# Attention with an adjacency bias on one core: setup laid out over seven periods, part of the key splits on GpSimd, high products of weighing first

**Trace summary.** The page is one execution under the profiler, slowest core; times in us unless marked ns, Lnnn a source line. Parts: engine busy times, 40 slices in busy tenths (PEclk is TensorE's granted clock), DMA queues, the critical chain, the costliest instruction groups (busy, mean ns, idle before and its releaser), DMA issues.

```text
span 743.1 us, 14680 instructions
## 1 busy us (share of the span) xinstructions
PE 697.4 (94%) x4799; PEld 475.5 (64%) x4799; DVE 605.8 (82%) x1297; ACT 436.0 (59%) x732; POOL 416.3 (56%) x421
## 2 busy tenths in 40 slices
PE   5769997999999999999999999999999999999988
PEld 4445442667666666766666666666667666666767
DVE  4879977679788887879787879797887889787896
ACT  3879464465656566465756565656565475756530
POOL 1655400556565647375655656565637475665567
PEclk8799999999999999999999999999999999999999
DMA  8369649798988878888889888788887898887472
GB/s 264 118 196 260 176 136 268 226 216 234 234 231 248 218 217 234 225 228 234 238 221 249 228 238 233 230 225 237 234 223 220 229 237 239 230 222 196 121 184 69
DMA packets 93244, 161.06 MB, mean 217 GB/s; under 512 B 20976, under 2 KB 41840, under 8 KB 93168
## 3 DMA queue, kind: packets, MB, share of 16 engines
q1 hardware_dynamic: 68432, 126.41, 61.9%
q10 hardware_dynamic: 24736, 33.72, 17.3%
HBM read 80.35 MB, written 8.39 MB: 119 GB/s over the span
## 4 chain that ended last, share of the span: by engine, by line
PE 52%; issue 10%; DMA 7%; DVE 5%; POOL 5%; SPq 5%; ACTq 3%; ACT 2%; DVEq 0%; POOLq 0%
PE bank L1386 29%; PE bank L1447 23%; DMA g_pair<-g_scratch 4%; SPq L406 3%; DMA out_y<-xy 3%; ACTq L738 3%; DVE rows L1066 2%; POOL wT L598 2%; DVE rows L1039 1%; SPq L358 1%; DVE top L1075 1%; ACT wT L756 1%; POOL a_op L584 1%; ACT rows L727 0%; POOL xy L605 0%
## 5 line engine op out<-in xcount | busy, mean ns | idle before, releaser
L1386 PE MATMUL bank<-v_sb,wT 128*128 128x256 f16 x2796 | 344.0, 273 | 12.1 <-POOL wT L598 11.4
L598 POOL TENSOR_TENSOR wT<-xT,wT 128x512 f16<-128x512 f32 x233 | 267.6, 1168 | 136.2 <-ACT wT L756 133.2
L1447 PE MATMUL bank<-top,a_op 128*128 128x512 f16 x1344 | 331.5, 379 | 5.9 <-DVE rows L1032 2.1
L1386 PEld LDWEIGHTS bank<-v_sb,wT 128*128 128x128 f16 x2796 | 272.6, 98 | 97.0 <-POOL wT L598 9.0
L756 ACT CAST wT<-xT 128x512 f16<-128x512 f32 x233 | 139.7, 612 | 128.2 <-PE bank L1386 80.0
L1447 PEld LDWEIGHTS bank<-top,a_op 128*128 128x128 f16 x1344 | 130.9, 98 | 116.0 <-DVE rows L1032 3.1
L727 ACT ACTIVATE rows<-rows,exp_bias,exp_scale 128x1024 f32<-128x1024 f32 x128 | 158.7, 1240 | 62.4 <-issue 37.4
L1039 DVE CUSTOM_DVE_ANT_0 rows<-bank,rows 128x512 f32<-128x512 f32 x256 | 173.7, 681 | 17.9 <-PE bank L1447 8.9
L1066 DVE STREAM_TRANSPOSE rows<-rows 128x1024 f32<-128x1024 f32 x128 | 158.1, 1238 | 1.7 <-ACT rows L727 1.7
L1024 DVE SCALAR_TENSOR_TENSOR rows<-rows,adj_scale,bank 128x512 f32<-128x512 f32 x64 | 47.7, 745 | 51.2 <-PE bank L1447 51.2
L584 POOL TENSOR_TENSOR a_op<-g_pair,a_op 128x512 f16<-128x512 f32 x15 | 17.9, 1194 | 100.6 <-ACT a_op L712 100.6
(11 more groups left out here) (114 smaller groups left out, 476.6 us busy)
## 6 DMA issues: line engine op xcount, KB each, us to landing
rows<-in_adj SPq DMA_DIRECT2D x128, 512.0 KB, 5.6
xT<-rows SPq DMA_DIRECT2D x488, 64.0 KB, 3.2
xT<-rows ACTq DMA_DIRECT2D x488, 64.0 KB, 3.1
rows<-in_x SPq DMA_DIRECT2D x8, 512.0 KB, 5.5
xy<-in_x SPq DMA_DIRECT2D x32, 128.0 KB, 4.4
g_scratch<-xT SPq DMA_DIRECT2D x16, 256.0 KB, 3.0
g_pair<-g_scratch SPq DMA_DIRECT2D x15, 256.0 KB, 5.5
out_y<-xy SPq DMA_DIRECT2D x30, 128.0 KB, 5.0
```

Source lines behind the costliest of these rows:

```text
L598: nc.gpsimd.tensor_tensor(split_piece(m, 1), exchanged(m), split_piece(m, 0), ALU.subtract).then_inc(split_lo, 1)
L1386: return nc.tensor.matmul(out_ap, stationary, moving, start=first, stop=last)
L1447: last = nc.tensor.matmul(ps[:], s, mv, start=first and k == 0, stop=k == 2, skip_group_check=True)
```

**Timings so far.**

| | us |
|---|---|
| time before, median of 3 (746.64 to 754.62) | 754.02 |
| the profiled execution's own time | 744.88 |
| its span | 743.1 |
| TensorE busy | 697.4 (94%) |
| VectorE busy | 605.8 (82%) |
| ScalarE busy | 436.0 (59%) |
| GpSimd busy | 416.3 (56%) |

**Reference program.**

```python
h = jnp.maximum(_layernorm(x, axis=-1), 0.0)
q = h @ Wq.T + bq
k = h @ Wk.T + bk
v = h @ Wv.T + bv
a = q @ k.T / jnp.sqrt(D) + adj + adj
y = x + jax.nn.softmax(a, axis=-1) @ v
```

**Change tried.** Setup is laid out anew on all engines, with seven periods of scores in it instead of six. Thirteen low halves of keys stay on VectorE, and fifteen, those of the sums T1 to T4 but for (0, T4), go to GpSimd with a semaphore of their own; whoever needs low halves now waits on the semaphore of the engine that makes them. The first two pieces of weights get their high halves, and the first its low half, ahead of the first steady period. In a steady period GpSimd's query work stands at other places, and the high query half stands one place later on ScalarE. Each piece of weighing waits for its high half, makes the eight products with it, then waits for its low half and makes four. The diff is cut: the same renaming of waits in other functions, the first part of ScalarE's and VectorE's orders of setup are left out.

```diff
@@ -43,23 +43,26 @@
 PIECES = 5
 EXP_LAG = 4
 WEIGH_LAG = 7
-SETUP = 6
+SETUP = 7
 LATE = 4 * (PERIODS - WEIGH_LAG) + 5
 LAST_UNITS = 3
 B11, B21, B22, T3, T1, T2, T4 = range(7)
 A11, A12, A21, A22, S1, S2, S3, S4 = range(8)
 
 HIGH_ORDER = (
-    (0, B11), (0, B21), (0, B22), (0, T1), (0, T3), (0, T2), (0, T4),
-    (1, B11), (1, B21), (1, B22), (1, T3), (1, T1), (2, B21), (2, B11),
-    (1, T2), (1, T4), (2, T1), (2, T3), (2, B22), (2, T2), (3, B11),
-    (2, T4), (3, B21), (3, T3), (3, T1), (3, T2), (3, B22), (3, T4),
+    (0, B11), (0, B21), (0, T1), (0, B22), (0, T3), (0, T2), (0, T4),
+    (1, B11), (1, B21), (1, T1), (1, B22), (1, T3), (2, B11), (1, T2),
+    (1, T4), (2, T1), (2, B21), (2, T3), (3, B11), (2, T2), (2, B22),
+    (3, B21), (2, T4), (3, B22), (3, T1), (3, T3), (3, T2), (3, T4),
 )
 LOW_ORDER = (
-    (0, B11), (0, B21), (0, B22), (0, T3), (0, T1), (1, B21), (1, B11),
-    (0, T2), (0, T4), (1, B22), (1, T3), (1, T1), (2, B21), (2, B11),
-    (1, T2), (1, T4), (2, T1), (2, T3), (2, B22), (2, T2), (3, B11),
-    (3, T2), (2, T4), (3, T3), (3, B21), (3, T1), (3, B22), (3, T4),
+    (0, B11), (0, B21), (0, B22), (0, T4), (1, B11), (1, B21), (1, B22),
+    (2, B11), (2, B21), (3, B11), (2, B22), (3, B21), (3, B22),
+)
+POOL_LOW_ORDER = (
+    (0, T1), (0, T3), (0, T2), (1, T1), (1, T3), (1, T2), (1, T4),
+    (2, T1), (2, T3), (2, T2), (2, T4), (3, T3), (3, T2), (3, T1),
+    (3, T4),
 )
 SUM_ORDER = (T1, T3, T2, T4)
 
...
@@ -292,9 +296,19 @@
 
             return HIGH_ORDER.index((q, i)) + 1
 
-        def low_keys(q, i):
-
-            return LOW_ORDER.index((q, i)) + 1
+        def low_keys(eng, q, *keys):
+
+            by_dve = [LOW_ORDER.index((q, i)) + 1 for i in keys if (q, i) in LOW_ORDER]
+            by_pool = [POOL_LOW_ORDER.index((q, i)) + 1 for i in keys if (q, i) in POOL_LOW_ORDER]
+            if by_dve:
+                eng.wait_ge(top_lo, max(by_dve))
+            if by_pool:
+                eng.wait_ge(top_lo_pool, max(by_pool))
+
+        def all_low_keys(eng):
+
+            eng.wait_ge(top_lo, len(LOW_ORDER))
+            eng.wait_ge(top_lo_pool, len(POOL_LOW_ORDER))
 
         def key_sums(q, i):
 
...
@@ -435,50 +449,53 @@
             load_rows(2)
             load_x(5)
             load_rows(3)
-            move_v(0)
             store_g(0)
             load_x(6)
             load_rows(4)
             load_rows(5)
+            move_v(0)
             load_g(1)
-            move_v(1)
             load_x(7)
             load_rows(6)
             load_rows(7)
+            move_v(1)
             sp.wait_ge(h_transposed, 10)
             load_rows(8)
-            move_v(2)
             sp.wait_ge(h_transposed, 12)
             load_rows(9)
+            move_v(2)
+            sp.wait_ge(h_transposed, 14)
+            load_rows(10)
+            low_keys(sp, 2, B11, B21, B22)
+            sp.wait_ge(t_made, 12)
+            load_rows(11)
+            low_keys(sp, 2, B11, B21, B22)
+            sp.wait_ge(t_made, 12)
+            load_rows(12)
             move_v(3)
             store_g(1)
-            sp.wait_ge(h_transposed, 14)
-            load_rows(10)
-            sp.wait_ge(top_lo, 19)
-            sp.wait_ge(t_made, 12)
-            load_rows(11)
-            sp.wait_ge(top_lo, 19)
-            sp.wait_ge(t_made, 12)
-            load_rows(12)
+            sp.wait_ge(h_transposed, 16)
+            load_rows(13)
             move_v(4)
             store_g(2)
-            sp.wait_ge(h_transposed, 16)
-            load_rows(13)
             load_g(2)
+            move_v(5)
             store_g(3)
-            move_v(5)
+            exchange_a(0)
             store_g(4)
             move_v(6)
-            exchange_a(0)
+            refill(0, 0)
             store_g(5)
+            sp.wait_ge(v_moved[0], 64 * (GROUPS // 2))
+            load_rows(14)
             move_v(7)
             store_g(6)
-            sp.wait_ge(v_moved[0], 64 * (GROUPS // 2))
-            load_rows(14)
-            refill(0, 0)
+            refill(0, 1)
             exchange_a(1)
             store_g(7)
-            refill(0, 1)
+            refill(1, 0)
+            exchange_a(2)
+            refill(1, 1)
 
             def period(n):
                 p, u = n // QUADS, n - EXP_LAG
...
@@ -589,6 +606,15 @@
                     nc.gpsimd.tensor_tensor(a_op[:, p % 2, 1, 4:8], comb[:], a_op[:, p % 2, 0, 4:8],
                                             ALU.subtract).then_inc(a_lo_done, 1)
 
+            def pool_low_key(q, i):
+                source = {B11: hf[q % 2][0][:, 0], B21: hf[q % 2][0][:, 1],
+                          B22: hf[q % 2][1][:, 1]}.get(i)
+                if source is None:
+                    source = tf[:, i - T3]
+                pool.wait_ge(top_hi, high_keys(q, i))
+                nc.gpsimd.tensor_tensor(top[:, i, q, 1], source, top[:, i, q, 0], ALU.subtract
+                                        ).then_inc(top_lo_pool, 1)
+
             def low(m):
                 if 0 <= m < 4 * PERIODS:
                     if m < LATE:
@@ -611,44 +637,64 @@
             key_sum_t3(0)
             key_sum_t2(0)
             key_sum_t4(0)
+            pool_low_key(0, T1)
             layernorm_factors(2)
+            pool_low_key(0, T3)
             layernorm_factors(3)
+            layernorm_factors(4)
+            pool_low_key(0, T2)
             query_sums(0)
-            layernorm_factors(4)
             layernorm_factors(5)
             key_sum_t1(1)
             key_sum_t3(1)
+            layernorm_factors(6)
+            pool_low_key(1, T1)
+            pool_low_key(1, T3)
             key_sum_t2(1)
-            layernorm_factors(6)
             key_sum_t4(1)
-            query_sums(1)
+            pool_low_key(1, T2)
+            pool_low_key(1, T4)
             key_sum_t1(2)
-            layernorm_factors(7)
             key_sum_t3(2)
             key_sum_t2(2)
             key_sum_t4(2)
+            layernorm_factors(7)
+            pool_low_key(2, T1)
+            pool_low_key(2, T3)
+            pool_low_key(2, T2)
+            query_sums(1)
+            pool_low_key(2, T4)
             key_sum_t1(3)
             key_sum_t3(3)
             key_sum_t2(3)
-            add_bias(0)
+            pool_low_key(3, T3)
+            pool_low_key(3, T2)
+            pool_low_key(3, T1)
+            key_sum_t4(3)
             query_low(1, 0)
             query_low(1, 1)
-            key_sum_t4(3)
+            pool_low_key(3, T4)
             add_bias(1)
+            add_bias(2)
+            add_bias(0)
             query_sums(2)
+            query_low(2, 0)
+            low(0)
 
             def period(n):
                 p = n // QUADS
                 low(4 * (n - WEIGH_LAG) + 1)
+                if n % QUADS == 3 and p + 1 < PAIRS:
+                    query_low(p + 1, 1)
+                low(4 * (n - WEIGH_LAG) + 2)
+                low(4 * (n - WEIGH_LAG) + 3)
+                low(4 * (n - WEIGH_LAG) + 4)
                 if n % QUADS == 1 and p + 1 < PAIRS:
                     query_sums(p + 1)
-                low(4 * (n - WEIGH_LAG) + 2)
-                low(4 * (n - WEIGH_LAG) + 3)
-                if n % QUADS in (2, 3) and p + 1 < PAIRS:
-                    query_low(p + 1, n % QUADS - 2)
+                if n % QUADS == 2 and p + 1 < PAIRS:
+                    query_low(p + 1, 0)
                 if n % QUADS in (2, 3) and p < PAIRS:
                     add_bias(2 * p + n % QUADS - 2)
-                low(4 * (n - WEIGH_LAG) + 4)
 
             for n in range(SETUP, PERIODS + WEIGH_LAG):
                 period(n)
@@ -669,7 +715,7 @@
...
@@ -707,6 +753,10 @@
                 act.wait_ge(combined, p + 1)
 
                 wait(act, w_done, 8 * (p - 1))
+                if p == 2:
+                    act.wait_ge(u_done, QUADS)
+                    for n in (QUADS - 2, QUADS - 1):
+                        act.wait_ge(t_done[n % 2], rounds(n, 4))
                 g = g_pair if p else g_out[:, 0, :, 0:2 * P].rearrange("p c (t q) -> p c t q", t=2)
                 nc.scalar.copy(a_op[:, p % 2, 0, 0:4].rearrange("p (t c) q -> p c t q", t=2), g[:])
                 nc.scalar.copy(a_op[:, p % 2, 0, 4:8], comb[:]).then_inc(a_hi_done, 1)
...
-            high_key(1, T4)
-            copy_h(6, 0)
-            normalise(7, 3)
-            high_key(2, T1)
-            copy_h(6, 1)
+            high_key(2, T4)
+            copy_h(7, 0)
+            h_for_bias(0)
+            copy_h(7, 1)
+            h_for_bias(1)
+            high_key(3, B22)
+            scale_adj(2)
+            high_key(3, T1)
+            high_query(1)
+            high_key(3, T3)
             high_v(8)
-            scale_adj(0)
+            high_key(3, T2)
             evict_g(2, 0)
-            copy_h(7, 0)
-            high_key(2, T3)
-            high_key(2, B22)
-            high_key(2, T2)
-            scale_adj(1)
+            h_for_bias(2)
+            h_for_bias(3)
             high_v(9)
```

(366 more changed lines are left out.)

62 lines of the change are left out of this document (21 added, 41 removed).

**Predicted.** TensorE was taken to bound the kernel after the first 140 us; 6 + 1 + 6 = 13 us less 1 us of new waits brings 754.0 to about 742 us, range 733 to 753.

**Effect.** Faster: a run takes 1.5% less time than it did.

| | before | after |
|---|---|---|
| time, median of 6 | 751.85 us (745.24 to 758.46) | 738.73 us (735.11 to 741.32) |
| ratio to before, 95% interval | 1 | 0.9846 (0.981 to 0.9882) |
| profiled execution, its own time | 744.88 us | 735.11 us |
| its span | 743.1 us | 733.4 us |
| TensorE, VectorE, GpSimd busy | 697.4, 605.8, 416.3 us | 693.4, 599.9, 433.7 us |

The ratio is a gain of 11.6 us on 751.85 (8.9 to 14.3). It is less than the 13.1 us between the two medians because ratios use fast runs alone, those within 1.5% of the fastest of their kernel, which leaves out one run of the kernel before (758.46 us). The two traces differ by 9.7 us.

A forecast was written before the change was run, and what follows sets the result against it.

The forecast's parts named there:

- 6 us of setup: From 60 to 131.4 us: the change takes about 6 of TensorE's 11.2 us of idle time.
- 1 us of clock: From 131.4 to 140 us: 1 us from the granted clock, 0.82 there, if the long idle before it goes.
- 1 us of new waits: Taken off the summed gain: some new waits of 1 us, at no named place.
- 6 us for weighing: Weighing: GpSimd's subtraction runs under eight products with the high half, taking 6 of the 10.1 us left.
- 10.1 us of waits: Weighing: TensorE's waits for GpSimd's subtraction, 11.4 us including the first 4.84, and 3.5 us at the end; 10.1 are left.
- VectorE gets back 13 us: Setup: a low half costs VectorE 0.875 us in the mean, so fifteen moved away give back 13 us.
- GpSimd takes on 18 us, and its gaps hold them: Setup: a GpSimd subtraction to f16 takes about 1.17 us; the added work, about 18 us, fits its gaps.
- The move frees what bounds setup: From 60 to 131.4 us: VectorE is busy 60.5 of 71.4 us, GpSimd 20.6; fifteen low halves move to GpSimd.
- The wait of 4.84 us at the first piece is worth having: First weighing: waits 4.84 us for GpSimd, behind the third query pair's high half; the new order makes that half earlier.

**Why the prediction was right.**

**Result and main cause.** Forecast were 742 us within 733 to 753 and a gain of about 12; measured were 738.73 us against 751.85 and a ratio of 0.9846, which is 11.6 us. The gain has two parts of nearly one size. With the old order inside a piece put back, so that the new setup and the new places of the query work in a steady period stood alone, the ratio was 0.9918 (0.9881 to 0.9955), 6.2 us; the order inside a piece (the eight products with the high half ahead of the wait for the low half) gave the other 5.4 us, and put alone into the kernel before it gave 7.7 us (ratio 0.9898, 0.9832 to 0.9963). The forecast said 6 us of setup and 1 us of clock, less 1 us of new waits, and 6 us for weighing.

**Weighing.** The argument was that eight products now hide GpSimd's subtraction. That is the mechanism. Once in four periods GpSimd stands for the G of the next query pair and then has a queue of low halves. TensorE starts again 3.1 us after GpSimd begins with the late G, and seven of TensorE's nine waits for low halves from 150 to 690 us in the kernel before stand at such a place. With twelve products behind the low half, in the old setup with fifteen low halves of keys moved to GpSimd, 2.8 us of a wait for G were hidden in the median of ten places. With eight ahead of it, in the kernel before with the new order alone, 3.7 us were hidden in the median of six. The 0.9 us between them is the time of the eight products. As an estimate from these medians, the twelve waits for G in that second trace would have cost TensorE about 14 us in the old order, where they cost 7.2; in the tail 0.9 us more came through. That G's late arrival starts these waits is read from the traces; what it is worth in time was not shown. With its load issued ahead of a 512 KB row load, GpSimd's wait for G fell from 35.8 to 16.8 us, and the ratio of the kernel before was 0.9919 (0.9873 to 0.9966), but over all runs the medians were 0.8 us apart, and TensorE's waits for low halves were 8.6 us in that trace against 6.6. The forecast put the term down to 10.1 us of waits without naming G; its size was right.

The two traces alone would have hidden this term: from 150 to 690 us TensorE is busy 532.72 us in the one and 532.30 in the other. The traced execution of the kernel before took 744.88 us where its runs went from 743 to 759, and it had few of these waits: 6.6 us, against 13.4 and 16.0 in two other kernels with the old setup and the old order inside a piece. An expectation of at most 1 to 3 us from the order was read out of this pair; with the order put back the kernel gave up 5.4 us.

**Setup.** The size of the gain came close, but not by the terms it was built on. Of TensorE's 11.2 us idle from 60 to 131.4 us the forecast counted on 6; TensorE worked 5.6 us more there. The start of weighing came 14.1 us earlier (117.35 against 131.42 us), but the third piece then waited 3.13 us for its high half, and score products waited for VectorE, so that 8.7 us were left at the eighth piece. In the timed runs 6.2 us show, and they include the new places in a steady period, which no run took apart. The new setup also has a wait of its own in the middle: from 150 to 690 us VectorE waits 14.9 us for rows of `adj`, and 22.2 and 28.3 us in the two other kernels with this setup (both traced in long runs, 753.83 and 760.03 us). TensorE waits 3.1, 8.2 and 8.0 us for VectorE's work on those rows. The five traces with the old setup show neither wait. Why the rows come later was not tried. The forecast's 1 us for new waits stands for this and for the third piece's 3.13 us, and was too small.

- *VectorE gets back 13 us.* Mis-sized. Its busy time in the whole kernel fell by 5.9 us (605.8 to 599.9). The low halves took 24.5 us before (28 of them, by group 13.8, 6.5 and 4.2), and the thirteen that stayed take 14.6 us (8.3, 5.3 and 1.0), so 9.9 us were saved and not 13: those that stayed take 1.12 us in the mean and not 0.875. Four reductions for the row bias, which also read two SBUF operands, take 2.6 us more (4.5 against 1.9). In the old setup, with the same fifteen moved, VectorE's busy time fell by 10.8 us (605.8 to 595.0).
- *GpSimd takes on 18 us, and its gaps hold them.* Right: 17.8 us for the fifteen, busy time 17.4 us up.
- *The move frees what bounds setup.* Half right. Moved alone, in the old setup, the fifteen low halves brought the first weighing 4.9 us forward and changed the time by nothing that could be measured (ratio 0.9996, 0.9955 to 1.0038). With the whole change but the fifteen on VectorE the kernel took 8.0 us more than with all of it (ratio 0.9953, 0.9909 to 0.9998). So the new setup needs the move, and the move alone brought nothing measurable.
- *The wait of 4.84 us at the first piece is worth having.* Wrong. With the first low half of the weights made ahead of the query's in the kernel before, that wait was 1.67 us, weighing began 5.6 us earlier in the trace (some 2.4 of them because the last scores before it came earlier in that execution), and the time was the same (ratio 1.0015, 0.9977 to 1.0054). Twice an earlier start of weighing brought nothing that could be measured. Both traces then show more waits for GpSimd in the middle (13.4 us, and 16.0 with the fifteen moved, against 6.6); whether the early start brings them on or they are the usual number, which the low trace of before lacks, stays open.

**The clock.** The forecast counted on 1 us of clock behind the first piece. Before, the granted clock was 0.82 from 131.4 to 140 us; after, it is 0.89 from 126 to 142 us, behind the wait at the third piece. So this loss moved and did not go. Over the whole span the traces have 0.981 and 0.984.

**What to carry to other kernels.**

Where TensorE makes several products of one operand's high half and one of its low half, put a wait between them and the high ones first: it hides the maker of the low half by the time of those products, here 0.87 us, every time that engine is late by at least that. A change that cuts rare waits is judged by timed runs with parts of it undone, not by one trace of each kernel. And an engine that stands in order for a DMA delays all that is behind it: look at what the load itself stands behind in its queue, and time the change, since here an earlier load halved that engine's wait without a safe gain in time.

**What the runs showed of the hardware that was not expected.**

VectorE's subtraction of two SBUF operands slows down while GpSimd subtracts or adds wide tiles in SBUF. In the kernel before, six low halves with sources in `rows` had a median of 0.684 us; after, where five of the six have such work of GpSimd beside them, 1.496 us. The effect is not new with the change: in the kernel before, those with sources in `xT` were already slowed (columns: minimum, median, maximum ns, first and last start):

```profile
L1002 DVE TENSOR_TENSOR top<-rows,top x6: 678/684/815, 20.8 to 69.8; 128x512 f16<-128x512 f32 x6
L1002 DVE TENSOR_TENSOR top<-xT,top x6: 678/923/1759, 38.6 to 86.5; 128x512 f16<-128x512 f32 x6
```

```profile
L1063 DVE TENSOR_TENSOR top<-rows,top x6: 686/1496/1772, 21.0 to 62.4; 128x512 f16<-128x512 f32 x6
L1063 DVE TENSOR_TENSOR top<-xT,top x6: 676/690/1668, 37.5 to 70.1; 128x512 f16<-128x512 f32 x6
L1068 DVE TENSOR_TENSOR rows<-bank,rows x8: 653/679/686, 33.1 to 95.4; 128x512 f16<-128x512 f32 x8
```

In neither trace did a low half on VectorE take more than 0.69 us with GpSimd idle beside it; the longest before, 1.76 us at 71.79 us, ran beside two of GpSimd's key sums. The same operation with one operand in PSUM (the last row) keeps its 0.679 us, also beside GpSimd's sums. This agrees with the Trainium skill, GPSIMD Engine Reference, section "Key points": GpSimd shares its SBUF interfaces with VectorE and contends with VectorE instructions that have two SBUF inputs. Work moved from VectorE to GpSimd can so be paid for in part by what stays.

Long waits can cost twice. In the run with the old order put back, TensorE stood idle for 3.59 us and then had half its clock, 1.2 of 2.4 GHz, for the next 2.9 us (granted clock 0.50), and 0.97 in the 4.3 us after those. The same 0.50 followed a wait of 3.41 us in the kernel before with the new order alone, and one of 2.48 us where G was loaded earlier. After a wait of 2.69 us in the kernel with the fifteen low halves moved alone, and after the waits of at most 1.91 us in the middle of the changed kernel, the granted clock stayed at 1.00, so the length of the wait alone does not decide it. The row behind the 3.59 us:

```profile
484.80:487.70 2.90, 2.81 (x13) 1.94 (x14) 0.00 (x0) 2.90 (x6) 2.90 (x4) 0.50 0.72 191
```

The Trainium skill, TensorE: Matmul & The Clock Gate, section "Part 1: The HAM clock gate", has the throttled state as the default that activity releases; the rows agree, at half the clock after the idle time and at 0.97 after 2.9 us of work.
